# Scan of a Mamba layer: block-diagonal state over two heads, C on both halves of the partitions, a new order within the slot

## The edit

- The state `hs` (and `hd`, `cd`, `erow`) takes 128 partitions: the state of even heads on partitions 0 to 63, that of odd heads on 64 to 127, with zeros in the other head's columns. One matmul with all 128 partitions then serves two heads, so that the state product has two matmuls in place of four.
- The increment is two matmuls, whose weights are `[B, 0]` and `[0, B]`: ScalarE writes B twice into `xrow`, with 64 zero columns between that GpSimd clears once.
- C is needed on both halves of the partitions: B and C now stand together in `bc`, and two loads a block copy C to the halves of `cc` (double_columns). The decay rows `erow` come in two loads of half the heads each.
- The group of B and C is projected, convolved and finished first of its block's three (channels).
- In the mixing product the even head of a pair is 128 wide, with the odd head's columns as well, and the odd head's matmul then overwrites its half with start=True.
- TensorE's order in a slot becomes transposes, output projection, B and C's product, work_out, projections, gather_state. VectorE adds the state of q-1 at the start of slot q, ahead of mask_products; ScalarE takes rows and output ahead of the gaps and the gate. The last tile's increment is left out.

```diff
@@ -881,16 +881,16 @@
...
         crow = k.sb("crow", [P, SEG_RING, HM * P])
-        erow = k.sb("erow", [S, SEG_RING, HM * P])
+        erow = k.sb("erow", [P, SEG_RING, 2, P])
         HALO = TAPS - 1
...
         xs = k.sb("xs", [P, 2, 2, BLK])
-        bt = k.sb("bt", [S, 2, BLK])
-        ct = k.sb("ct", [S, 2, BLK])
-        hs = k.sb("hs", [S, 2, DI])
+        bc = k.sb("bc", [P, 2, BLK])
+        cc = k.sb("cc", [P, 2, BLK])
+        hs = k.sb("hs", [P, 2, DI])
         ps_r = k.ps("r", [P, 2, BLK])
...
@@ -898,9 +898,10 @@
...
         segment_in = [k.sem(f"segment_in{u}") for u in range(SEG_RING)]
+        cc_in = k.sem("cc_in")
         def segment_landed(engine, i):
-            engine.wait_ge(segment_in[i % SEG_RING], 32 * (i // SEG_RING + 1))
+            engine.wait_ge(segment_in[i % SEG_RING], 48 * (i // SEG_RING + 1))
...
@@ -911,8 +912,20 @@
...
                          ).then_inc(segment_in[u], 16)
-            sp.dma_start(erow[:, u, :], cum_d[1, rows, :].rearrange("h l -> (h l)").partition_broadcast(S)
-                         ).then_inc(segment_in[u], 16)
+            for half in range(2):
+                sp.dma_start(erow[half * S:(half + 1) * S, u, :, :],
+                             cum_d[1, rows, :].rearrange("(j k) l -> k j l", k=2)[half].partition_broadcast(S)
+                             ).then_inc(segment_in[u], 16)
+        def double_columns(sp, n):
+            sp.wait_ge(sem["xs_ready"], G * n + 1)
+            if n > 0:
+                sp.wait_ge(sem["cd_ready"], TB * (n - 1) + 1)
+                sp.wait_ge(sem["g_ps"], TB * (n - 1) + 1)
+            for half in range(2):
+                sp.dma_start(cc[half * S:(half + 1) * S, n % 2, :], bc[S:, n % 2, :]).then_inc(cc_in, 16)
...
@@ -928,6 +941,10 @@
...
             return [v for v in every if first_slot(*v) + lag == slot]
+        def channels(g):
+            return (g + G - 1) % G
...
@@ -956,11 +973,12 @@
...
             act.wait_ge(sem["raw_ps"], i + 1)
+            col = channels(g)
             if n >= 1:
...
                 act.wait_ge(sem["xs_ready"], i - G + 1)
-            nc.scalar.activation(cv[:, g, :], ps_r[:, b, :], ACT.Identity, bias=cb[:, g:g + 1],
-                                 scale=cw[:, g, HALO:TAPS]).then_inc(sem["raw_ready"], 1)
+            nc.scalar.activation(cv[:, g, :], ps_r[:, b, :], ACT.Identity, bias=cb[:, col:col + 1],
+                                 scale=cw[:, col, HALO:TAPS]).then_inc(sem["raw_ready"], 1)
             nc.scalar.activation(raw[:, n % 2, g, HALO:], ps_r[:, b, :],
...
@@ -977,7 +995,7 @@
...
                 op = nc.vector.scalar_tensor_tensor(out=cv[:, g, :], in0=raw[:, n % 2, g, j:j + BLK],
-                                                    scalar=cw[:, g, j:j + 1], in1=cv[:, g, :],
+                                                    scalar=cw[:, channels(g), j:j + 1], in1=cv[:, g, :],
                                                     op0=ALU.mult, op1=ALU.add)
...
@@ -990,19 +1008,13 @@
...
             dve.wait_ge(sem["tanh_done"], n * G + g + 1)
-            if g < 2:
-                op = nc.vector.scalar_tensor_tensor(out=xs[:, u, g, :], in0=th[:, g, :], scalar=1.0,
-                                                    in1=cv[:, g, :], op0=ALU.add, op1=ALU.mult)
-            else:
-                for i, to in enumerate((bt, ct)):
-                    rows = slice(i * S, (i + 1) * S)
-                    op = nc.vector.scalar_tensor_tensor(out=to[:, u, :], in0=th[rows, g, :], scalar=1.0,
-                                                        in1=cv[rows, g, :], op0=ALU.add, op1=ALU.mult)
-            op.then_inc(sem["xs_ready"], 1)
+            to = bc[:, u, :] if g == 0 else xs[:, u, g - 1, :]
+            nc.vector.scalar_tensor_tensor(out=to, in0=th[:, g, :], scalar=1.0, in1=cv[:, g, :], op0=ALU.add,
+                                           op1=ALU.mult).then_inc(sem["xs_ready"], 1)
...
             wait_bank(pe, "conv", n, g)
-            nc.tensor.matmul(ps_r[:, bank_of("conv", n, g), :], wx[:, g * P:(g + 1) * P], ut[:, n * BLK:(n + 1) * BLK],
+            nc.tensor.matmul(ps_r[:, bank_of("conv", n, g), :], wx[:, channels(g) * P:(channels(g) + 1) * P], ut[:, n * BLK:(n + 1) * BLK],
                              start=True, stop=True).then_inc(sem["raw_ps"], 1)
...
@@ -1088,6 +1100,7 @@
...
                         load_segment(sp, i)
+                    double_columns(sp, 0)
...
@@ -1251,11 +1264,11 @@
...
                                             ALU.mult).then_inc(da_ready, 1)
-                    for step in convolve(dve, 0, 1):
-                        step()
-                    for step in convolve(dve, 0, 2):
-                        step()
-                    for g in range(G):
+                    silu(dve, 0, 0)
+                    for g in range(1, G):
+                        for step in convolve(dve, 0, g):
+                            step()
+                    for g in range(1, G):
                         silu(dve, 0, g)
...
@@ -1311,11 +1324,11 @@
...
             mx = s.sb("mx", [P, 2, HM, P])
-            cd = s.sb("cd", [S, 2, HM, P])
-            xrow = s.sb("xrow", [P, 2, DI + S])
+            cd = s.sb("cd", [P, 2, 2, P])
+            xrow = s.sb("xrow", [P, 2, DI + 3 * S])
             xdt = s.sb("xdt", [P, 2, DI])
             xdec = s.sb("xdec", [P, 2, DI])
-            hd = s.sb("hd", [S, DI])
+            hd = s.sb("hd", [P, DI])
             zt = s.sb("zt", [P, BLK])
...
@@ -1330,6 +1343,10 @@
...
+            def b_places(q):
+                return xrow[:, q % 2, DI:].rearrange("p (k s) -> p k s", k=3)[:, 0::2, :]
             def place(q):
...
@@ -1352,6 +1369,8 @@
...
                         load_segment(sp, i)
+                        if i % TB == 1 and i > TB:
+                            double_columns(sp, i // TB)
...
@@ -1371,16 +1390,15 @@
...
+                    nc.gpsimd.memset(xrow[:, :, DI + S:DI + 2 * S], 0.0).then_inc(sem["cleared"], 1)
                     scale_rows(0)
-                    for q in range(NT):
+                    for q in range(NT - 1):
...
                             pool.wait_ge(sem["hs_ready"], q)
-                        nc.gpsimd.tensor_tensor(heads(hd[:, :]), heads(hs[:, q % 2, :]),
-                                                decay[0:S, 1, q, :].unsqueeze(2).to_broadcast([S, HM, PM]),
+                        nc.gpsimd.tensor_tensor(heads(hd[:, :]), heads(hs[:, q % 2, :]), per_head(decay[:, 1, q, :]),
                                                 ALU.mult).then_inc(sem["hd_ready"], 1)
-                        if q + 1 < NT:
-                            scale_rows(q + 1)
+                        scale_rows(q + 1)
...
@@ -1406,7 +1424,8 @@
...
                             act.wait_ge(sem["st_ps"], i - 1)
-                        nc.scalar.activation(xrow[:, i % 2, :], ps_a[:, 0:DI + S],
+                        nc.scalar.activation(xrow[:, i % 2, 0:DI], ps_a[:, 0:DI], ACT.Copy)
+                        nc.scalar.activation(b_places(i), ps_a[:, DI:DI + S].unsqueeze(1).to_broadcast([P, 2, S]),
                                              ACT.Copy).then_inc(sem["xrow_ready"], 1)
...
@@ -1452,16 +1471,16 @@
...
                             tanh(act, m, g)
-                        for m, g in z_due(q - 1):
-                            take_gate(m, g)
-                        if q + 2 < NT:
-                            take_gaps(q + 2)
                         if q + 1 < NT:
...
                                 take_sums(n - 2)
+                        if q + 2 < NT:
+                            take_gaps(q + 2)
+                        for m, g in z_due(q - 1):
+                            take_gate(m, g)
                         if q + 2 < NT:
...
@@ -1484,8 +1503,6 @@
...
                         dve.wait_ge(sem["g_ps"], i + 1)
-                        if i > 0:
-                            dve.wait_ge(sem["st_ps"], i)
                         nc.vector.tensor_tensor(gm[:, i % 2, :], ps_v[:, 0:P], upto[:, :],
...
@@ -1505,14 +1522,15 @@
...
                         segment_landed(dve, i)
-                        nc.vector.tensor_tensor(cd[:, i % 2, :, :], erow[:, u, :].rearrange("p (h l) -> p h l", h=HM),
-                                                ct[:, n % 2, cols].unsqueeze(1).to_broadcast([S, HM, P]),
+                        dve.wait_ge(cc_in, 32 * (n + 1))
+                        nc.vector.tensor_tensor(cd[:, i % 2, :, :], erow[:, u, :, :],
+                                                cc[:, n % 2, cols].unsqueeze(1).to_broadcast([P, 2, P]),
                                                 ALU.mult).then_inc(sem["cd_ready"], 1)
...
                         dve.wait_ge(sem["hd_ready"], q + 1)
-                        nc.vector.tensor_tensor(hs[:, 1 - q % 2, :], hd[:, :], ps_v[0:S, STATE_AT:STATE_AT + DI],
+                        nc.vector.tensor_tensor(hs[:, 1 - q % 2, :], hd[:, :], ps_v[:, STATE_AT:STATE_AT + DI],
```

(59 more changed lines are left out.)

## The computation

```python
z, xBC, dt = jnp.split(x @ W_in, [D_INNER, D_INNER + CONV_DIM], axis=-1)
xBC = jax.nn.silu(conv_b + sum(xp[:, k:k + L, :] * conv_w[:, k] for k in range(4)))
xh, Bmat, Cmat = jnp.split(xBC, [D_INNER, D_INNER + D_STATE], axis=-1)
dt = jax.nn.softplus(dt + dt_bias); A = -jnp.exp(A_log)
# in chunks of 128 rows (c), l and s rows of one chunk, h head, n state, p channel
dA = jnp.einsum('bclh,h->bhcl', dtc, A); A_cum = jnp.cumsum(dA, axis=-1)
Lmat = jnp.exp(segsum(dA)); xdt = xh * dtc[..., None]
Y_diag = jnp.einsum('bcln,bcsn,bhcls,bcshp->bclhp', Cc, Bc, Lmat, xdt)
states = jnp.einsum('bcln,bhcl,bclhp->bchpn', Bc, jnp.exp(A_cum[..., -1:] - A_cum), xdt)
# step over the chunks: h_next = h * exp(A_cum[last]) + states, prevs are the h before
Y_off = jnp.einsum('bcln,bchpn,bhcl->bclhp', Cc, prevs, jnp.exp(A_cum))
Y = (Y_diag + Y_off + xh * D[:, None]).reshape(Bsz, L, D_INNER) * jax.nn.silu(z)
Y = Y * jax.lax.rsqrt(jnp.mean(Y * Y, axis=-1, keepdims=True) + EPS) * norm_w
out = (Y @ W_out) @ W_lin + b_lin
```

## Where the time went without the edit

| | |
|---|---|
| time, median of 3 runs | 2574.78 us (2538.23 to 2575.72) |
| the profiled execution's own time | 2537.09 us |
| its span, slowest core (core 3) | 2535.4 us (all cores 2509.7 to 2535.4) |
| mean granted TensorE clock of the cores | 0.864 to 0.874 |
| busy over the span | PE 90%, DVE 83%, ACT 73%, GpSimd 10% |

### Its profile

One profiled execution on the slowest core, in us unless ns is written; L12 is line 12 of the kernel. 1 busy time (PEld: TensorE's weight loads), 2 busy tenths in 40 slices (PEclk: granted clock), 3 DMA queues, 4 the chain that ended last, 5 costly groups with the idle time before them and its releaser, 6 DMA issues. The chain is left out here.

```text
span 2535.4 us, 64771 instructions; the slowest of 8 cores (2509.7 to 2535.4 us)
## 1 busy us (share of the span) xinstructions
PE 2286.4 (90%) x27989; PEld 1925.1 (76%) x27989; DVE 2109.2 (83%) x3038; ACT 1850.4 (73%) x2428; POOL 249.5 (10%) x280
## 2 busy tenths in 40 slices
PE   4099999999999999999999999378999999989999
PEld 4099999999999999999999999364555455554455
DVE  6899999999999999999999999677656655647266
ACT  4499999999999999999999998355444444433022
POOL 0001000000100100100000010024322322210000
PEclk8599999999999999999999999656656666559999
DMA  8576566567566567666656630411111111119600
GB/s 253 151 209 193 201 193 216 180 205 207 180 207 208 175 199 215 196 201 194 199 192 200 193 117 2 151 29 57 50 42 46 45 44 44 44 47 320 237 1 9
DMA packets 140760, 370.82 MB, mean 146 GB/s; under 512 B 15205, under 2 KB 42597, under 8 KB 139194
## 3 DMA queue, kind: packets, MB, share of 16 engines
q1 hardware_dynamic: 137050, 364.90, 46.4%
q10 hardware_dynamic: 3424, 1.79, 0.4%
HBM read 361.52 MB, written 5.11 MB: 145 GB/s over the span
## 5 line engine op out<-in xcount | busy, mean ns | idle before, releaser
L697 ACT ACTIVATE att_side<-gat_left,gat_right 128x1024 fp8e4<-128x1024 f32 x1320 | 1385.3, 1137 | 38.6 <-DVE att_sel L791 37.6
L811 PE MATMUL att_ps_v<-gat_vals,att_sel 128*128 128x132 f16 x16384 | 1137.1, 221 | 103.2 <-DVE att_sel L791 94.7
L811 PEld LDWEIGHTS att_ps_v<-gat_vals,att_sel 128*128 128x128 fp8e4 x16384 | 1002.4, 97 | 113.6 <-DVE att_sel L791 105.7
L819 PE MATMUL att_ps_v<-gat_vals,gat_mask 128*128 128x132 f16 x8192 | 699.5, 220 | 0.9 <-issue 0.9
L791 DVE TENSOR_TENSOR att_sel<-att_side,gat_mask 128x1024 uint32<-128x1024 uint32 x512 | 627.9, 1230 | 13.7 <-issue 3.3
L819 PEld LDWEIGHTS att_ps_v<-gat_vals,gat_mask 128*128 128x128 fp8e4 x8192 | 537.2, 96 | 1.1 <-issue 1.1
L775 DVE TENSOR_SCALAR att_side<-gat_left,att_neg_right 128x1024 uint8<-128x1024 f32 x728 | 524.2, 754 | 0.0
L150 DVE TENSOR_SCALAR gat_mask<-gat_adjr 128x2048 uint8<-128x2048 f32 (+1 forms) x273 | 317.7, 1164 | 22.5 <-DMA gat_adjr<-in_adj_w_dram 15.5
L141 POOL TENSOR_TENSOR gat_adjr<-gat_adjr,gat_ident 128x128 f32<-128x128 f32 x64 | 58.7, 921 | 1435.5 <-DMA gat_adjr<-in_adj_w_dram 1435.5
L1489 DVE TENSOR_TENSOR scan_gm<-scan_ps_v,ssm_upto 128x128 f32<-128x128 f32 x64 | 18.6, 291 | 208.7 <-PE scan_ps_v L1608 205.6
L962 ACT ACTIVATE ssm_cv<-ssm_ps_r,ssm_cb,ssm_cw 128x512 f32<-128x512 f32 x48 | 37.3, 776 | 141.9 <-PE ssm_ps_r L1005 141.9
(11 more groups left out here) (293 smaller groups left out, 2248.2 us busy)
## 6 DMA issues: line engine op xcount, KB each, us to landing
gat_adjr<-in_adj_w_dram SPq DMA_DIRECT2D x512, 512.0 KB, 5.0
gnn_adjr<-in_adj_own_dram SPq DMA_DIRECT2D x16, 2048.0 KB, 13.6
ssm_crow<-cum_d SPq DMA_DIRECT2D x64, 256.0 KB, 3.5
gat_left<-left_t SPq DMA_DIRECT2D x120, 128.0 KB, 6.0
ssm_erow<-cum_d SPq DMA_DIRECT2D x64, 128.0 KB, 3.9
gat_mask<-in_x_dram SPq DMA_DIRECT2D x4, 1024.0 KB, 13.6
att_d<-att_att SPq DMA_DIRECT2D x8, 512.0 KB, 6.2
rows_xr<-in_x_dram SPq DMA_DIRECT2D x4, 1024.0 KB, 11.3
```

The lines of the kernel that those rows point to most:

```text
L697: op = nc.scalar.activation(side[:, step % SIDE_RING, hh, j % ST, :], left[:, run % 2, hh, :], ACT.Sigmoid, bias=right[:, t, h:h + 1], sca ...
L811: nc.tensor.matmul(ps[:, b, hh * HC:(hh + 1) * HC], sel[:, step % SEL_RING, hh, i, b * P:(b + 1) * P].bitcast(F8), vals[:, k * ST + i, pai ...
L819: return nc.tensor.matmul(ps[:, b, 0:COLS].rearrange("p (h x) -> p h x", h=HP)[:, :, HC // 2:HC], masks.place(mask, w * NT + t).squeeze(1) ...
```

## A guess before measuring

The prediction took TensorE to bound the scan. Added TensorE work in sixteen blocks, plus 30 to 70 us, taken as 30 to 35, gave 2605 us, range 2520 to 2650 us.

## Measured

Faster: a run takes 4.1% less time than it did.

The kernel after takes 2424.88 us (median; 2418.55 to 2461.79), the kernel before 2538.23 us (2526.97 to 2575.72): the ratio is 0.959, with a 95% interval of 0.950 to 0.968. The kernel is 4.1% faster. Medians here are over all executions; ratios and intervals leave out slow ones, in which the cores of one die ran longer at a lower clock.

The account below looks back on a forecast made before the run.

Parts of the forecast that it names:

- That TensorE bounds the scan: In the scan, near 8.7 us for each of 64 slots, TensorE is the bound: busy 20.00 us at clock 0.50.
- That the clock would stay low after each wait: In the scan, the gate wait falls only to 2.3 us; low-clock time stays near 26 of a block's 35 us.
- That the wide mixing product costs 0.6 us at the full clock in each slot: Mixing product in each slot: heads' overlap lost, 1.05 to 2.1 us at low clock, 0.59 to about 1.15 at full.
- That the state product saves nothing: State product in the scan: eight 64x64 matmuls (1.05 us at low clock) made into four 128x128 (1.15 us) save nothing.
- That VectorE gains 0.3 us a slot from the halved decay columns: VectorE in the scan: 0.3 us less in a slot because cd halves; VectorE isn't the bound.
- The sum and its start: Scan: a block grows by 2 to 3 us; sixteen blocks add 30 to 70 us, taken as 30 to 35.
- The strongest way to the other side: In the scan, reordering shortens the wait, clock stays up: slot about 7.3 us, kernel about 2490 us; faster 0.19.

## Afterwards

### Why the prediction was wrong

It forecast 2605 us, about 1% slower, and gave 2520 to 2650 us; measured were 2424.88 us, 4.1% faster. The scan that was changed runs in 64 slots, one for each tile of 128 rows; four slots make a block, and in a block a projection has to wait for a gate that VectorE still reads in its bank. The main cause of the measured outcome is TensorE's clock in the scan. Before, TensorE ran 447 of the scan's 546 us at the low level of its two (1.2 and 2.4 GHz), after 77 of 427 us. At the low clock work takes about twice as long (two matmuls of a projection 2.08 us against 1.12 us), so that this saves 184 us, and 63 us of it go to added work.

**That TensorE bounds the scan: right.** It was busy for all of 20 us at a granted clock of 0.50, and idle for only 40 of the scan's 546 us. After the change the bound is looser: with the mixing product 64 wide again, 63 us of its work were taken away and the scan became 3 us shorter.

**That the clock would stay low after each wait: the step that failed.** The forecast took 26 us of low clock in every block of 35 us as given, and priced the added work by it. It had read only what comes before most falls of the clock, a wait of 2 to 3 us for the gate, and rightly saw that the wait would stay: after, most blocks have one of about 2.1 us, and there are 18 low stretches where there were 15. It didn't ask what brings the clock back. Before, TensorE worked on for 20 us without a gap behind such a wait, and from 2200 to 2252 us for 52 us without one, and was still at 0.50; the low stretches reach 93 us. After, 15 of 18 end in under 4 us. The profile before showed that being busy was not enough. The Trainium skill (TensorE: Matmul & The Clock Gate, "HAM oscillation — how this bites in real kernels") tells that gaps on TensorE bring the clock down again and again. This trace agrees on the fall, at waits of 2 to 3 us. That activity releases the throttle, as the same page of the Trainium skill has it ("What's actually happening"), can't be read from the profile's busy time alone, as the 20.00 busy us at 0.50 show.

**What ended the low stretches.** Runs show three parts. The first is the width of the matmul that forms the state's increment, with its weights: padding its weights from 64 to 128 columns with zeros, with the same columns streamed and the same 634 ns a matmul, made the kernel before 2.1% faster (ratio 0.979, 0.965 to 0.992) and its scan 43 us shorter; narrowing it in the new layout made the scan 48 us longer, although that took a little work away (291 to 285 us). The second is the order within the slot: alone it took the scan from 546 to 498 us; taken away from the kernel after, it cost 26 us on the slowest core but 10 us on the median of the eight. The third is the remainder of the layout (other operations of VectorE, C by loads, B and C first) with an increment whose halves overlap: 498 to 470 us, not divided further. The width of the state product had no effect (424 us of scan with either, median of the cores). What stays open is why the increment counts and the state product doesn't: the padded matmul has a longer weight load too (286 ns against 179 ns, medians), and no run separates its load from its width. Nor is it known why the clock falls without a wait: with the kernel after and its mixing product 64 wide it did so ten times in 31, once behind 6.00 us in which TensorE was busy throughout.

**That the wide mixing product costs 0.6 us at the full clock in each slot: the right mechanism, the wrong size.** The overlap of two heads on opposite halves is lost, as foreseen, but the product went from 0.59 to 1.57 us, so 0.98 us in each of 64 slots, 63 us. The Trainium skill (TensorEngine Tiling (Array Packing), "Key Properties") states that independent tiles of the array work in parallel; the trace agrees: eight 64-wide matmuls of 128 columns took 1.05 us at the low clock, four 128-wide ones 1.15 us. On the kernel before, the wide product costs 26 us of scan on the slowest core and about nothing on the median of the eight; with the new order it costs 34 and 23 us; in the kernel after only 3 us, because there the fuller slot leaves fewer idle and low-clock us (42 and 77 against 74 and 134).

**That the state product saves nothing: right.** Eight matmuls took 0.58 us at the full clock, four wide ones about 0.55 us.

**That VectorE gains 0.3 us a slot from the halved decay columns: right for the layout, but the order's cost was left out.** In the old order, going from 512 elements on 64 partitions to 256 on 128 takes this product from 677 to 419 ns, in the new order from 1091 to 830 ns (medians). The new order makes it 0.41 us longer in either layout, more than the layout gives. In the new order the product runs beside GpSimd's scaling of the rows in most slots: in the kernel after, it took 0.41 us in the 3 of 61 slots (1720 to 2130 us) where it met no GpSimd instruction, and 0.83 us in the 58 where it did for over 0.3 us. In the kernel before it met GpSimd too and stayed at 0.68 us, so that overlap alone doesn't explain it. Whether the longer product lengthened TensorE's waits was not tested.

**The sum and its start: two slips.** From its own terms, 26 of a block's 35 us at the low clock with 1.1 us more in a slot there and 0.6 us at the full clock, a block grows by about 3.9 us, and not by 2 to 3; sixteen blocks would have given some 62 us. And it started from 2575 us, the median of the three executions then known; five gave 2538 us. Neither turns the forecast to faster; the second accounts for 37 us of the distance.

**The strongest way to the other side** named the clock's return and gave 2490 us, with a chance of 0.19 for faster. The clock did come back, but a shorter wait isn't what the runs show as its cause. With the new order alone the low-clock time fell from 447 to 286 us although TensorE waited longer in all, 63 us idle against 40 us. And with the kernel after and its mixing product 64 wide, waits of 3.1 us come in most blocks, longer than the 2.7 us before, and 24 of 31 low stretches still end in under 4 us. The 7.3 us for a slot was too much, too; it takes 6.8 us.

### What to carry to other kernels

When a stretch shows TensorE fully busy at half its clock, price a change first by what it does to the clock: look for what came just before the clock fell and, separately, for what ran while it failed to come back. Here a half-width matmul that overlaps with no other took the same 634 ns as a full one, so padding one is a cheap test: 64 zero columns of weights gave 2%. Don't count TensorE work taken away as a gain while it still waits in each block; 63 us of it were worth 3 us here. And where cores differ in clock, compare all of them: the slowest core alone gave 26 us for two changes that moved the median core by about nothing and by 10 us.

### What the hardware showed that I had not expected

- TensorE stayed at 0.50 for up to 93 us, the last 52 us of them without a gap; after the change a low stretch ended in under 4 us in 15 of 18 cases. Waits of 3.1 us, with the mixing product 64 wide, didn't make the low stretches long either (24 of 31 under 4 us), and ten of those 31 began with no such wait.
- A matmul with half of its weights zero and half of its output unused made the kernel faster by 2.1%, at the same 634 ns each.
- The same VectorE product of 128x256 elements took 419 ns in one order of the slot and 830 ns in the other (medians), that of 64x512 elements 677 and 1091 ns.
- The same scan took from 522 to 574 us on the eight cores of one execution, with the clock at 0.72 down to 0.63, in the kernel before with an even mixing product 128 wide.
